# Window attention with a gated convolution: where GpSimd takes the power of the group variance and VectorE forms the shift

## The edit

In step 14 GpSimd's power moves from between the square and the first sum of the strip to the place directly behind the three subtractions of the maxima, ahead of the whole strip sum. VectorE's shift moves from behind the residual and the next strip's first bias to the place directly behind the move of the values. The next pivot stays where it was. Nothing else is changed.

```diff
-                def sum_strip(t, u, n, first, between=None):
+                def sum_strip(t, u, n, first):
...
                         nc.gpsimd.tensor_tensor(y_dev[:, 0], strip, row, ALU.subtract).then_inc(y_summed, 1)
                         pool.wait_ge(y_summed, 4 * t + 1)
                         nc.gpsimd.tensor_tensor(y_dev[:, 1], y_dev[:, 0], y_dev[:, 0], ALU.mult).then_inc(y_summed, 1)
-                        if between is not None:
-                            power(between)
                         nc.gpsimd.tensor_tensor(y_acc[:, 0], y_acc[:, 0], y_dev[:, 0], ALU.add).then_inc(y_summed, 1)
...
                     for i in range(NCH):
                         subtract(t, i)
+                    if isinstance(j, int) and j == NW - 2:
+                        power(n + 1)
                     if prev:
...
-                            sum_strip(t - 1, 1 - u, n, isinstance(j, int) and j == 1, n + 1 if isinstance(j, int) and j == NW - 2 else None)
+                            sum_strip(t - 1, 1 - u, n, isinstance(j, int) and j == 1)
...
                     if more:
                         move_values(t + 1, 1 - u)
+                    if end_near:
+                        scale_and_shift(n + 1)
                     if prev:
                         residual(t - 1, 1 - u, *before(n, j))
                     if more:
                         add_bias(t + 1, 0, 0 if last else kind_of(j + 1 if isinstance(j, int) else j))
                     if end_near:
-                        scale_and_shift(n + 1)
                         next_pivot(n + 1)
```

## What the kernel has to compute

```python
def _gn(v, G=32, eps=1e-5):            # group norm, 3 channels a group, one mean and variance per image
    g = v.reshape(B_, H_, W_, G, C_ // G)
    m = jnp.mean(g, axis=(1, 2, 4), keepdims=True)
    s = jnp.var(g, axis=(1, 2, 4), keepdims=True)
    return ((g - m) / jnp.sqrt(s + eps)).reshape(v.shape)

# layer 0: shifted-window attention (7 x 7 windows, 3 heads of 32 channels)
qkv = windows(roll(_gn(x))) @ qkv_w + qkv_b
attn = softmax(q * scale @ k.T + bias_window + mask)
x = x + unroll((attn @ v) @ proj_w + proj_b)
# layer 1: depthwise 5 x 5 convolution as a gate
h = _gn(x)
x = x + (conv(h, kernel) * alpha + bias) * h + h
```

## Baseline

| | |
|---|---|
| median of 3 runs | 8166.45 us (8163.03 to 8173.14) |
| the profiled execution | 8175.51 us, span 8173.3 us |
| TensorE matmul / weight load, busy | 89% / 77% |
| VectorE, ScalarE, GpSimd, busy | 75%, 71%, 66% |
| mean granted TensorE clock | 0.953 of full |
| attention phase | to about 6280 us of the span |
| the power (line 488) | 34 times, 0.711 us each (median) |

### Profiler output for the unedited kernel

How to read it: one execution, slowest core, us unless ns; L and a number is a source line. 1 busy time by engine, 2 the same in 40 slices (tenths; PEclk the granted TensorE clock), 3 DMA queues, 4 the chain that set the end, 5 groups by cost and what they waited for, 6 DMA issues and landing times. The chain is left out here.

```text
span 8173.3 us, 340497 instructions
## 1 busy us (share of the span) xinstructions
PE 7314.5 (89%) x114923; PEld 6276.1 (77%) x114923; DVE 6165.0 (75%) x11843; ACT 5786.0 (71%) x10835; POOL 5365.6 (66%) x4283
## 2 busy tenths in 40 slices
PE   7999999999999999999999999999995677787776
PEld 5888878888888888888888788888884676676666
DVE  6888888888888888888888888888884444444443
ACT  5676766766667667766766666666664788888787
POOL 4777776776777767777777767777774455555554
PEclk9999999999999999999999999999997898999898
DMA  4333333333333333333333333333323798888897
GB/s 134 87 85 83 83 86 81 83 84 82 84 87 85 81 84 87 84 81 85 86 84 84 84 81 84 83 84 86 87 71 104 167 203 191 189 194 194 189 204 158
DMA packets 1106582, 889.54 MB, mean 109 GB/s; under 512 B 960869, under 2 KB 990904, under 8 KB 1100772
## 3 DMA queue, kind: packets, MB, share of 16 engines
q1 hardware_dynamic: 1101796, 859.97, 43.4%
q0 software_dynamic: 3584, 13.69, 0.5%
HBM read 518.89 MB, written 355.49 MB: 107 GB/s over the span
## 5 line engine op out<-in xcount | busy, mean ns | idle before, releaser
L1347 PE MATMUL psum<-z,band 128*64 128x112 f32 x24576 | 1390.0, 269 | 465.9 <-ACT z L1324 396.8
L1347 PEld LDWEIGHTS psum<-z,band 128*64 128x64 f32 x24576 | 1254.4, 142 | 601.6 <-ACT z L1324 521.7
L529 POOL TENSOR_TENSOR y_dev<-y_strip,pivot_row 112x672 f32<-112x672 f32 x480 | 775.0, 1615 | 1433.1 <-DVE y_strip L841 1433.1
L594 ACT ACTIVATE k_sb<-psum,b_keys 32x392 f32<-32x392 f32 x2048 | 1143.1, 582 | 799.9 <-PE psum L994 769.8
L1324 ACT ACTIVATE z<-y_img,rows 128x116 f32<-128x116 f32 x3072 | 1483.6, 579 | 316.9 <-DMA y_img<-y_patch 249.8
L1356 POOL TENSOR_TENSOR y_img<-gated_z,y_img 128x464 f32<-128x464 f32 x512 | 959.2, 1900 | 886.1 <-DVE gated_z L1377 885.9
L482 POOL TENSOR_TENSOR t_sb<-t_sb,mx 113x441 f32<-113x441 f32 (+1 forms) x1536 | 1257.9, 845 | 309.5 <-DVE mx L810 305.9
L994 PE MATMUL psum<-k_sb,q_sb 96*49 96x147 f32 x16384 | 1324.1, 292 | 7.8 <-DVE k_sb L825 6.7
L1377 DVE SCALAR_TENSOR_TENSOR gated_z<-psum,small,z 128x464 f32<-128x464 f32 x768 | 538.1, 701 | 1010.5 <-PE psum L1347 1005.6
L994 PEld LDWEIGHTS psum<-k_sb,q_sb 96*49 96x49 f32 x16384 | 1011.4, 125 | 221.3 <-issue 194.3
L618 ACT ACTIVATE pt<-psum 113x588 f32<-113x588 f32 x1024 | 664.0, 649 | 490.5 <-PE psum L1031 490.4
(11 more groups left out here) (102 smaller groups left out, 12227.0 us busy)
## 6 DMA issues: line engine op xcount, KB each, us to landing
y_img<-y_patch SPq DMA_DIRECT2D x128, 1392.0 KB, 11.6
out<-y_img SPq DMA_DIRECT2D x512, 294.0 KB
xres<-in_x SPq DMA_DIRECT2D x485, 252.0 KB
xin<-in_x SPq DMA_DIRECT2D x470, 252.0 KB
y_patch<-y_strip SPq DMA_DIRECT2D x1152, 70.9 KB
y_patch<-y_strip SPq DMA_DIRECT2D x384, 73.5 KB
y_patch<-y_strip SPq DMA_DIRECT2D x288, 60.8 KB
xres<-in_x SPq DMA_DIRECT2D x485, 34.1 KB
```

The costliest lines, as they stand in the source:

```text
L529: nc.gpsimd.tensor_tensor(y_dev[:, 0], strip, row, ALU.subtract).then_inc(y_summed, 1)
L594: nc.scalar.activation(dst, src, ACT.Identity, bias=shift).then_inc(k_evac[h][i], 1)
L1347: mm = nc.tensor.matmul(conv_bank(g)[rows_, BLK * i + b0:BLK * i + b0 + OUTB], band[:, block, CG * g + i, rows_], z[g % 3][:, i, NWB * blo ...
```

## A guess before measuring

GpSimd's work holding VectorE's shift, with ScalarE and TensorE waiting behind it, was taken as the bound at each image's end. Keys 1.6 us earlier, 31 times, gave 50 us and 8116 us, between 7965 and 8145.

## On the chip

The kernel now needs 2.2% less time.

The changed kernel takes 7991.2 us (median of 4 runs, 7985.67 to 7993.65) against 8168.45 us before (4 runs, 8163.03 to 8173.14). The ratio is 0.9779, with a 95% interval of 0.9767 to 0.9791: 177 us less. The profiled execution has a span of 7989.6 us. In the two profiled executions the attention now ends near 6103 us where it ended near 6280, and the convolution behind it takes 1886 us where it took 1893; that execution before was 7 us above the median. So the gain lies in the attention: 177 us, 5.7 us for each of the 31 images that have a successor.

What follows compares the result with a forecast made beforehand.

Steps and rivals of the forecast that it cites:

- What bounded the kernel: End of each image: GpSimd's work holds VectorE's shift for 3.10 us; ScalarE waits 6.92 us, TensorE 6.87 us.
- The step that failed: Next pivot's two instructions held by GpSimd's strip run as the shift was; keys begin 1.6 us earlier an image, 50 us.
- The case named as the second: Pivot held for the first strip operation alone or not: 5.9 us an image, 183 us, about 7983 us; three in ten.
- the main forecast: Pivot held as the shift was: xT done near 3157.1, keys near 3157.2 instead of 3158.89; 50 us gained, 8116 us.
- The way to slower: Earlier shift waits for late power, delays residual; pivot's hold outlasts today's: 0.7 us an image, 8188 us; slower 0.03.

## Afterwards

### Why the direction was right and the size wrong

**What bounded the kernel: right.** Before, the shift stood behind GpSimd's power, and the power in the middle of GpSimd's strip sums; so VectorE waited 3.35 us for the power and the shift was then held 3.10 us by the two sums behind it. ScalarE and TensorE stood still for nearly 7 us at the end of each image. With the change the shift takes 0.16 us and ScalarE doesn't wait.

**The main cause of the gain is the early power alone.** With the power early and the shift put back in its old place the kernel took 7987 us, ratio 0.9774 (0.9758 to 0.9790); the whole change took 7991 us, ratio 0.9779 (0.9767 to 0.9791). What counts is that the power's result doesn't come out in the middle of a GpSimd run without pauses. Moving the power a little, between subtraction and square, brought nothing (one run, 8178.56 us beside 8173.43), because the shift then stood 4.36 us through the rest of the run.

**The step that failed: how long the pivot is held.** The forecast had the next pivot's two small instructions meet GpSimd's strip sums, which was right, and held to the end of that run, as the shift had been; so xT, the next strip's input, would move only 0.8 us earlier and the keys' matmuls begin 1.6 us earlier (1.7 by the forecast's own times). Measured, the first was held 1.36 us and the second 1.40 us, each by the one GpSimd instruction that it met, and the keys' wait fell from 6.87 to 1.89 us. One trace row, the shift's 3.10 us, had been taken for the rule. Giving GpSimd a pause of some 0.08 us between its two sums in the kernel before cut that hold to 1.55 us (one run, 8145.26 us beside 8173.43): the shift had stood through two instructions because there was no pause between them. The Trainium skill ("SBUF — State Buffer", "SBUF: two separate sides") has whichever of the two engines starts first hold the shared port for its whole instruction. The pivot's first hold agrees: it began 0.27 us into a GpSimd instruction and ended with it. The second was issued 0.03 us ahead of the GpSimd instruction that held it, and the shift's 4.36 us through three instructions is more than that sentence gives.

**The case named as the second.** A hold by the first strip operation alone, or none, had been given three chances in ten, with keys that begin 5.9 us earlier, 183 us and 7983 us. The time came there, though by another sum, so that it fits so closely is luck. Both of the pivot's instructions were held, one after the other, and TensorE waited 5.0 us an image less; 2.0 us more came from the clock, which the main forecast left out and this case only named. From the keys' start to the end of the weighted values took 4.37 us before, at a granted clock of 0.50 (1.2 GHz), and 2.33 us after, at 1.00 (2.4 GHz). Of these 7.0 us an image 5.7 were measured (177 us over 31 images), so 1.3 were lost elsewhere. The residual's waits for the loaded strip xres, which neither case had, rose from 45.8 to 81.1 us over 29 images, 1.2 us an image, and TensorE's waits behind them from 12.2 to 29.1 us, 0.6 us an image. The other half of the loss isn't accounted for; the clock that falls behind such waits may be it.

**What stands next is a load.** With the pivot ahead of the residual too, nothing at the end of an image is held any more, and the kernel still took 8002 us, ratio 0.9793 (0.9777 to 0.9809). The waits for xres rose to 196.9 us over 29 images, and TensorE waited for xT 86.6 us in all, where it had waited 83.9: no longer behind the hold, but behind late loads in other strips. Behind one such wait, of 4.17 us, its granted clock was 0.50 (1.2 GHz) for 4.4 us. So what was saved at the hold went into the load's turn.

**What stays open.** Why the pivot's second instruction got in behind the square although GpSimd went on to the sums without a pause, and the shift didn't, isn't settled. The form of the instruction is ruled out: the pivot as a product of two tensors was held 1.25 us all the same, and the shift as a plain product 4.37 us. Three differences are left. The shift came 0.05 to 0.11 us behind the start of its GpSimd instruction and the pivot 0.16 us or later; in the changed kernel, though, the pivot was issued 0.03 us ahead of the square and got in as well, which speaks against this one. The pivot met an instruction that had begun behind a pause. And the pivot's instruction works on 96 x 96 elements, the shift on 96 x 2, which no run varied. A run with six memsets ahead of the shift moved it too little to tell.

**The way to slower didn't occur.** The forecast had given three chances in a hundred that the earlier shift would wait for a late power and delay the residual. The power ended at 3062.14, ahead of the move of the values (3062.34), so the shift waited for nothing.

### What to carry to other kernels

When a small VectorE instruction between SBUF tiles shows many times its shortest duration and ends with a GpSimd instruction, suspect that it is held; look for where GpSimd pauses before saying how long the next one will be, and measure it, since the pivot was let in without a pause. Put a GpSimd result that another engine waits for ahead of a long GpSimd run, not into it. Price a removed TensorE wait with the clock that it gives back, and look for the transfer that had slack only while the engines stood still.

### What the runs showed of the hardware that was not expected

- A VectorE instruction on 96 x 2 elements, 0.16 us alone, took 4.37 us while GpSimd ran three instructions without a pause, 3.10 us with two, and 1.55 us when a pause of some 0.08 us lay between those two.
- The same instruction, beginning 0.27 us into a GpSimd instruction that had a pause behind it, took 1.36 us. One on 96 x 96 elements, 0.27 us alone, that began 0.16 to 0.17 us into the square took 1.21 us as a tensor_scalar and 1.25 us as a tensor_tensor, though the next GpSimd instruction followed without a pause.
- GpSimd's own instructions were not lengthened by this: the square took 1.31 us and the sum behind it 1.60 us, as before.
